# Two-layer graph network on 8 cores: 160 of the 256 adjacency loads are given five forms by turns

## The edit

Steps 76 to 235 are cut into 16 blocks of ten. Each block takes one of five forms: the whole row as before (40 steps); the same DMA with a limit of 4,096 or of 2,048 on its last dimension (30 steps each); two DMAs of half a row each, both counted on the buffer's semaphore, which then has to reach 32 more instead of 16 (30 steps); and rows of two tiles side by side (30 steps), for which the host stores steps g and g+1 interleaved, so that a DMA takes 8 KB out of every 16 KB. The bytes of a step, its place in the ring and what computes on it stay the same.

```diff
+WHOLE_ROWS, ROWS_OF_4K, ROWS_OF_2K, TWO_HALVES, PAIRED_ROWS = range(5)
+MIXED_FROM, MIXED_BLOCK = 76, 10
+MIXED = [WHOLE_ROWS, ROWS_OF_4K, ROWS_OF_2K, TWO_HALVES, PAIRED_ROWS, WHOLE_ROWS, ROWS_OF_2K, PAIRED_ROWS,
+         ROWS_OF_4K, TWO_HALVES, WHOLE_ROWS, TWO_HALVES, ROWS_OF_4K, PAIRED_ROWS, ROWS_OF_2K, WHOLE_ROWS]
+
+def form_of_step(g):
+    n = (g - MIXED_FROM) // MIXED_BLOCK
+    return MIXED[n] if 0 <= n < len(MIXED) else WHOLE_ROWS
...
         def adj_wait(engine, g):
-            engine.wait_ge(adj_loaded[g % ADJ_RING], 16 * (g // ADJ_RING + 1))
+            engine.wait_ge(adj_loaded[g % ADJ_RING],
+                           sum(32 if form_of_step(e) == TWO_HALVES else 16 for e in range(g % ADJ_RING, g + 1, ADJ_RING)))
...
-                for i, (lo, hi) in enumerate(zip(cuts_of(g), cuts_of(g)[1:])):
-                    loaded = adj_loaded[g % ADJ_RING] if i == 0 else piece_loaded[g, i]
-                    sp.dma_start(adj_in[:, g % ADJ_RING, lo:hi], adj[g][:, lo:hi]).then_inc(loaded, 16)
+                form = form_of_step(g)
+                if form in (ROWS_OF_4K, ROWS_OF_2K):
+                    sp.dma_start(adj_in[:, g % ADJ_RING, :], adj[g], max_dma_last_dim=4096 if form == ROWS_OF_4K else 2048
+                                 ).then_inc(adj_loaded[g % ADJ_RING], 16)
+                elif form == TWO_HALVES:
+                    sp.dma_start(adj_in[:, g % ADJ_RING, 0:TILE // 2],
+                                 adj[g][:, 0:TILE // 2]).then_inc(adj_loaded[g % ADJ_RING], 16)
+                    sp.dma_start(adj_in[:, g % ADJ_RING, TILE // 2:TILE],
+                                 adj[g][:, TILE // 2:TILE]).then_inc(adj_loaded[g % ADJ_RING], 16)
+                elif form == PAIRED_ROWS:
+                    pair = g - g % 2
+                    rows_of_two = adj[pair:pair + 2].rearrange("s p f -> (s p f)").rearrange("(p s f) -> p s f", p=P, s=2)
+                    sp.dma_start(adj_in[:, g % ADJ_RING, :], rows_of_two[:, g % 2, :]).then_inc(adj_loaded[g % ADJ_RING], 16)
+                else:
+                    for i, (lo, hi) in enumerate(zip(cuts_of(g), cuts_of(g)[1:])):
+                        loaded = adj_loaded[g % ADJ_RING] if i == 0 else piece_loaded[g, i]
+                        sp.dma_start(adj_in[:, g % ADJ_RING, lo:hi], adj[g][:, lo:hi]).then_inc(loaded, 16)
...
+        steps = ordered.reshape(BLOCKS * BLOCKS, P, tj * blk)
+        for g in range(0, BLOCKS * BLOCKS, 2):
+            if form_of_step(g) == PAIRED_ROWS:
+                steps[g:g + 2] = steps[g:g + 2].transpose(1, 0, 2).reshape(2, P, tj * blk)
```

More of the change, by code:

```diff
@@ L1195 @@
         parts[0] = np.concatenate([weights, parts[0].reshape(P, -1)], axis=1)
-        in_maps.append({"in_x": np.concatenate([part.reshape(-1) for part in parts]),
-                        "in_adj": ordered.reshape(BLOCKS * BLOCKS, P, tj * blk), **shared})
+        steps = ordered.reshape(BLOCKS * BLOCKS, P, tj * blk)
+        for g in range(0, BLOCKS * BLOCKS, 2):
+            if form_of_step(g) == PAIRED_ROWS:
+                steps[g:g + 2] = steps[g:g + 2].transpose(1, 0, 2).reshape(2, P, tj * blk)
+        in_maps.append({"in_x": np.concatenate([part.reshape(-1) for part in parts]), "in_adj": steps, **shared})
     nc = bacc.Bacc("TRN2", target_bir_lowering=False, num_devices=1, dynamic_dma_scratch_size=2048)
```

## The program it belongs to

```python
x, adj: (8192, 128) float32, (8192, 8192) int32 of 0 and 1, symmetric, with ones on the diagonal

def _L0_gnn_ref(x, adj, W, b):
    a = (adj == 1).astype(x.dtype)
    deg = jnp.sum(a, axis=1, keepdims=True)
    agg = jnp.einsum('ij,jf->if', a, x) / deg
    return agg @ W.T + b

def _L1_gnn_ref(h, adj, W, a):
    wh = h @ W
    e = wh @ a[:F_OUT, :] + (wh @ a[F_OUT:, :]).T
    e = jnp.where(e > 0, e, 0.2 * e)
    e = jnp.where(adj > 0, e, NEG_BIG)
    return jax.nn.elu(jax.nn.softmax(e, axis=-1) @ wh)

h = jnp.maximum(_layernorm(x), 0.0)
x = x + _L0_gnn_ref(h, adj, L0_gnn_W, L0_gnn_b)
h = jnp.maximum(_layernorm(x), 0.0)
x = x + _L1_gnn_ref(h, adj, L1_gnn_W, L1_gnn_a)
```

## Where the time went without the edit

| what | before |
|---|---|
| time, median of 2 runs | 835.54 us |
| span of the profiled execution, slowest core (0) | 835.0 us |
| spans of the 8 cores | 829.6 to 835.0 us |
| TensorE matmul busy | 658.9 us (79%) |
| VectorE busy | 570.0 us (68%) |
| ScalarE busy | 210.1 us (25%) |
| read from HBM, by one core | 272.76 MB, 327 GB/s over the span |
| mean granted TensorE clock, both dies | 0.971 |

### Its profile

The page is one execution under the profiler, slowest core; times in us unless marked ns, Lnnn a source line. Parts: engine busy times, 40 slices in busy tenths (PEclk is TensorE's granted clock), DMA queues, the critical chain, the costliest instruction groups (busy, mean ns, idle before and its releaser), DMA issues. The chain is left out here.

```text
span 835.0 us, 14175 instructions; the slowest of 8 cores (829.6 to 835.0 us)
## 1 busy us (share of the span) xinstructions
PE 658.9 (79%) x5440; PEld 548.5 (66%) x5440; DVE 570.0 (68%) x1367; ACT 210.1 (25%) x455; POOL 25.8 (3%) x31
## 2 busy tenths in 40 slices
PE   4897666666669888887887988887887879878796
PEld 3796545545558676776776867666665758767686
DVE  6765538676676758667676776857656577667767
ACT  5682117667430201102020010201101020112222
POOL 0000000000000000000000000000000000100000
PEclk9999999999999999999999989999999999999999
DMA  9999999999999999999999999999999999999993
GB/s 277 337 341 339 332 340 341 333 341 336 337 304 326 328 334 329 336 336 327 340 337 336 329 334 334 342 336 333 337 335 342 336 332 337 336 337 340 337 325 127
DMA packets 38495, 273.86 MB, mean 328 GB/s; under 512 B 4273, under 2 KB 4658, under 8 KB 5554
## 3 DMA queue, kind: packets, MB, share of 16 engines
q1 hardware_dynamic: 38450, 273.30, 97.8%
HBM read 272.76 MB, written 0.52 MB: 327 GB/s over the span
## 5 line engine op out<-in xcount | busy, mean ns | idle before, releaser
L1009 PE MATMUL agg_ps<-h,eq 128*128 128x258 f16 x4032 | 508.0, 281 | 152.2 <-PEq L346 126.3
L1009 PEld LDWEIGHTS agg_ps<-h,eq 128*128 128x128 f16 x4032 | 393.2, 100 | 254.3 <-issue 162.6
L729 DVE TENSOR_SCALAR eq<-adj_in 128x2048 f16<-128x2048 int32 (+1 forms) x259 | 314.9, 1216 | 225.7 <-DMA adj_in<-in_adj 223.4
L1052 PE MATMUL strip_ps<-y,prob 128*128 (+1 forms) x1024 | 128.1, 278 | 4.4 <-issue 2.5
L1052 PEld LDWEIGHTS strip_ps<-y,prob 128*128 128x128 f32 x1024 | 120.6, 193 | 7.8 <-issue 4.5
L467 ACT ACTIVATE agg_raw<-agg_ps 128x258 f32<-128x258 f32 x63 | 23.6, 385 | 366.5 <-PE agg_ps L1009 365.0
L859 DVE SCALAR_TENSOR_TENSOR prob<-r_row,g_col,mask 128x1024 f32<-128x1024 f32 (+3 forms) x67 | 82.7, 1236 | 3.0 <-ACT g_col L538 0.8
L456 ACT ACTIVATE gt<-adj_in,cst 128x2048 uint8<-128x2048 int32 x32 | 63.4, 1997 | 48.6 <-DMA adj_in<-in_adj 48.5
L412 POOL TENSOR_TENSOR head<-head,a_and_b 128x512 f32<-128x512 f32 x16 | 20.2, 1262 | 686.9 <-DVE head L758 628.3
L758 DVE SCALAR_TENSOR_TENSOR head<-agg_raw,scale_deg,head 128x128 f32<-128x128 f32 x126 | 36.8, 348 | 1.5
L485 ACT ACTIVATE log_var<-mean_var,cst 128x4 f32<-128x4 f32 (+2 forms) x21 | 6.2, 296 | 122.0 <-DVE mean_var L767 122.0
(11 more groups left out here) (120 smaller groups left out, 225.6 us busy)
## 6 DMA issues: line engine op xcount, KB each, us to landing
adj_in<-in_adj SPq DMA_DIRECT2D x254, 1024.0 KB, 9.6
head<-in_x SPq DMA_DIRECT2D x3, 1024.0 KB, 17.1
adj_in<-in_adj SPq DMA_DIRECT2D x3, 512.0 KB, 8.1
head<-in_x SPq DMA_DIRECT2D x1, 640.0 KB, 4.5
head<-in_x SPq DMA_DIRECT2D x1, 512.0 KB, 5.4
adj_in<-in_adj SPq DMA_DIRECT2D x2, 256.0 KB, 7.9
out_rows<-adj_in SPq DMA_DIRECT2D x2, 192.0 KB, 1.9
out_rows<-adj_in SPq DMA_DIRECT2D x1, 128.0 KB, 1.8
```

Source lines behind the costliest of these rows:

```text
L729: nc.vector.tensor_scalar(eq[:, g % EQ_RING, part], adj_in[:, g % ADJ_RING, part], 1.0, None, ALU.is_equal).then_inc(eq_made if g < CHUNKS ...
L1009: mm = nc.tensor.matmul(agg_ps[:, bank, 0:HW], rows, h[:, j, 0:HW], start=first, stop=last)
L1052: mm = nc.tensor.matmul(strip_out(i), prob[:, n % PROB_RING, i * P:(i + 1) * P], y[:, rows, :], start=(n == 0 and i % PER_BANK == 0), stop ...
```

## Forecast, written ahead of the run

The prediction took the adjacency load, 3.12 us a step at 336 GB/s, to bound the kernel. It added 2.3 us to 835.5 us for 837.8 us, and predicted 837.5 us, range 832 to 847 us.

## Measured

Slower: a run takes 2.2% more time than it did.

The changed kernel took 854.51 us (2 runs, 852.26 to 856.77) against 835.54 us: ratio 1.0216, 95% interval [1.0192, 1.024]. That the kernel is slower is clear; the interval holds 2%, so whether it is slower by over 2% is not. The forecast was 837.5 us with a range of 832 to 847 us, and a chance of 0.08 for slower by over 2%. The time lies outside the range.

The account below looks back on a forecast made before the run.

Parts of the forecast that it names:

- The bound: Between 240 and 800 us the adjacency loads set the pace, queue packets filling 97.8% of the DMA engines; TensorE about 18% left.
- the price of the forms: Over the 160 touched steps: +1.4 us for small pieces and +0.9 us for rows of two tiles.
- the five forms differ little: In the 160 touched steps, the forms cost nearly the same; the change moves not one byte fewer.
- the discount: For 90 steps in smaller pieces, a tenth of 14 us was taken, +1.4 us, reading 227 GB/s as a gap.
- three loads in flight let the next step cover a late piece: In the touched steps, the next load makes up for a late piece; given no size of its own.
- Paired rows: The 30 steps with rows of two tiles cost an estimated 1% of 94 us, +0.9 us.
- The rival way, faster by more rate: Shorter pieces or half DMAs give 90 steps 2% more rate, 5.6 us, ending about 830 us; no chance of its own.

## Review

### Why the prediction was wrong

The bound was read rightly. The adjacency loads set the pace before and after: the DMA engines are 97.8% and 97.5% busy, the compare waits for the loads (162.3 and 170.4 us between 240 and 800 us), and TensorE has slack. What failed is the price of the forms.

**The main cause: two half DMAs whose 4 KB pieces lie 8 KB apart.** The prediction held that the five forms differ little and gave the half steps no price of their own. That is the first step that failed. With these 30 steps put back to whole rows the ratio to the kernel before fell from 1.0216 to 1.0084, 11 us of the 18; with them alone it was 1.0114, 9.5 us. Their stretches ran at 289 to 306 GB/s on the slowest core, against 335 to 341 GB/s at the same times of that core in the kernel before, with engines as full. Neither the piece size nor the second DMA does it: in all 160 steps, strided halves took 868.15 us (one execution), the same two DMAs of the same 4 KB packets from packed halves 842.79 us, and with three of four DMAs at 4 KB pieces 12 KB apart 843.82 us. So it is the pitch of 8 KB. Why this pitch costs and 12 KB doesn't, no run here shows; other pitches of 4 KB pieces, such as 16 KB, were not run. The Trainium skill, "DMA: Bandwidth & Descriptors", section "Latency and other measured facts", tells of copies whose row pitch is a large power of two: they ran at 103 GB/s with a pitch of 4 MiB and at 214 GB/s with 4 KiB of padding added to it. The 12 KB run agrees in so far as a pitch moved by 4 KB ends the loss; no run here has so large a pitch.

Part of this cost is uneven sharing. In the profiled executions the cores' spans lie 13.0 us apart in the changed kernel, 3.8 us once the halves are undone and 5.4 us before. The mean of the eight spans rose by 15.7 us (832.9 to 848.6), the slowest core's by 20.0 us. With the halves alone, over all executions, the mean rose by 4.9 us and the slowest core's by 8.8 us.

**The second step that failed is the discount.** The prediction had a price at hand, 320 against 336 GB/s where small pieces arrive at the kernel's end, 14 us for 90 steps, and then took a tenth of it, 1.4 us, because a slice of 227 GB/s looked like a gap between steps. The row of that slice doesn't bear this out: the DMA engines were busy for 0.91 of it, so a gap explains about 0.09 x 336 = 30 GB/s of the 109 that are missing. The packet records of that slice (814 to 816 us, kernel before) show what stood in it: 93 packets of 4 KB with a mean of 282 ns, against the 159 ns that most such packets take. They are the halves of a row, 4 KB out of every 8 KB, the very form that turned out dearest. The slice of 394 GB/s, 818 to 820 us, holds 167 packets of 2 KB and 109 of 4 KB, with means of 84 and 167 ns, near their floor. That the full 14 us would have come near the measured 18 is partly luck, as it sets one average on three forms with very different prices.

**The second cause: 9 ns for each packet, which almost nothing hides.** The median packets took 309, 159 and 84 ns for 8, 4 and 2 KB: two of 4 KB take 9 ns more than one of 8, and two of 2 KB 9 ns more than one of 4. With 2 KB packets in all 160 steps the kernel took 865.96 us, 0.20 us more a step; 30 steps are 5.9 us. Packed 4 KB halves cost 8.4 us / 160 = 0.053 us a step, about 1.6 us for the 30 steps of 4 KB rows if one DMA costs as two. The sum, 7.5 us, covers the 7.0 us that remain without the halves. The trace with the halves undone gives 3.4 us to the 2 KB steps and 1.7 us to the 4 KB steps, by step times as a mean of the cores. The Trainium skill, "DMA: Bandwidth & Descriptors", section "Why small descriptors are slow (HBM only)", tells of a fixed overhead of about 3 cycles per packet and 32 bytes of metadata for each DMA operation; the traces agree that there is a fixed part, and for each packet it is 9 ns here.

**That three loads in flight let the next step cover a late piece** failed for the same reason. The engines are 99 to 100% busy in the stretches of every form, so there is no idle time in which a longer packet could be made up for: with 2 KB packets in all 160 steps, the packets' own means add 0.22 us to a step on each engine, and the kernel took 0.20 us more a step.

**Paired rows** were forecast at +0.9 us for 30 steps. They were not run alone. In the trace with the halves undone their steps took 0.03 us more than the same steps before, 0.8 us for 30, which agrees; in the changed kernel it was 0.09 us, 2.7 us.

**The rival way, faster by more rate**, has no support: the forms that filled all 160 steps (halves in three layouts, 2 KB packets) all lost, by 1.0 to 4.1%.

Left open in part: the halves' share lies between 9.5 and 11 us, while 30 of the 160 steps of the uniform run would be 6.4 us. The spans hint at why. As a mean of the eight cores, 30 half steps cost 4.9 us (830.0 to 834.9), 0.16 us a step, and 160 cost 28.2 us (829.7 to 857.8), 0.18 us a step, much the same. By how much the slowest core lies above the mean grew by 3.9 us with 30 half steps and by 5.8 us with 160, so this part hardly grows with their number. The run with 160 is one execution, so it is a hint and no more; and the interval of the run with halves alone, 6.4 to 12.5 us, holds both 6.4 and 11.

### What to carry to other kernels

Where a kernel is bound by its loads and its DMA engines are full, count packets and look at the pitch in HBM before counting bytes: at 9 ns a packet and 8 rows an engine, cutting 8 KB rows into 2 KB cost 0.20 us on a step of 3.12 us. If only half of each 8 KB row is wanted at a time, store the halves packed; the same two DMAs then cost 8 us instead of 34, and 10 us with the 4 KB pieces 12 KB apart. A rate deficit at the only place where a trace shows the new form is the best price there is; don't discount it without a row that explains it, and look at the DMA share of that row before calling it a gap.

### What the runs showed of the hardware that was not expected

- A packet's time has a sharp floor, 309, 159 and 84 ns for 8, 4 and 2 KB, which is 9 ns plus 37.5 ns for each KB; 4-byte semaphore packets have a median of 9 ns. The mean of 8 KB packets, 387.6 ns, is the floor plus a tail of slow ones. Each added packet costs its 9 ns almost in full in the means too (9.2 ns from 8 to 2 KB, 6.8 ns from 8 to 4 KB): the tail doesn't hide it.
- A DMA that takes 4 KB of every 8 KB lets the rate of a core swing between 139 and 418 GB/s within microseconds. In the one execution with 160 such steps the first ten took 3.51 us each (3.18 before) and the fourth ten 3.23 us (3.17 before); in blocks of ten between whole rows the rise was 0.11 to 0.13 us a step.
- Strided halves in 30 steps cost the slowest core more than the average one: in four executions the mean of the spans was 834.9 us, 4.9 us above the kernel before, and the slowest core's 840.8 us, 8.8 us above.
